# A gated attention block on one core: a new opening order, and x1's transposes a step later

## The chip, the cores and the metric

The kernel runs on one core of a Trainium2 chip. Time is device time in microseconds (us) of the whole launch; the median of three runs of the kernel before is 282.56 us (280.95 to 282.57). One further execution was profiled, and all rows come from it.

## The reference

Inputs are x and ctx, 32 sequences of 128 tokens by 256 channels in f32. Per sequence:

```
x = x + tanh(g_xattn) * attention(layernorm(x), ctx, ctx)     # 16 heads of 16 channels, Wq Wk Wv Wo with biases
x = x + tanh(g_ffn)   * (layernorm(x) @ (ternary(Wf) * mean|Wf|).T)
```

The attention reshapes to (batch, length, heads, 16) and contracts with `bhid,bhjd->bhij` straight from that layout: each token attends over its own 16 heads, so the score matrices are 16 x 16, one per token. Layernorm is (x - mean) / sqrt(var + 1e-5).

## The kernel before, in words

A tile is one sequence (128 tokens on the partitions, 256 channels); four tiles are a group, whose projections are made together with 512 columns. Each engine has its own program, and all are written as loops over steps s; at step s a stage works on tile s - LAG, with LAG: ln1 0, turn 1, project 5, score 13, value 14, out 19, x1t 20, ffn 20. The engines meet by semaphores only, and each does its program strictly in the written order.

- ln1: DVE takes mean and variance of x (L562, L564). POOL makes rstd in small operations on one column (L341 adds epsilon, L343 is the power -0.5, L345 makes -mean * rstd) and writes xn (L348).
- turn: PE transposes xn and ctx of the tile into one PSUM bank (L743). ACT copies the bank rounded to f32r (xc_hi, L449), DVE writes the remainder (xc_lo, L599). Products with both parts make up for the rounding.
- project: six chunks per group (Q, K, V by two halves of 128 channels), two in each of the first two steps of a group and one in each of the others. A chunk is six matmuls of 512 columns (L719). ACT copies it with its bias (L438), and issues its write to a DRAM scratch (L420); two PSUM banks alternate. SP reads it back in another layout (read_q, read_k, read_v, L238 to L268) into q_z, k_z and v_z, which are zero outside their blocks: the fills on POOL (L337, L376 to L380), ACT (L394) and DVE (L497) make these zeros once.
- score: 32 small matmuls (L667), DVE subtracts the row maximum, PE transposes the result (turn_probs, L682) into half of the bank p_tx, ACT makes two exponentials from it (L475).
- value: 32 small matmuls (L699) and DVE divides and transposes (L580 to L593). SP writes four tiles of attention to DRAM (write_attn, L272) and reads them back turned (read_attn, L280), two steps before the first out of the group.
- out: PE multiplies by Wo (L763); DVE adds it to x (x1, L610) and takes statistics (L615, L617); POOL normalizes to x1n as above (L341 to L348).
- x1t: PE transposes x1n into the other half of p_tx (L753), ACT copies it rounded (L461), DVE writes the remainder (L604). ffn: PE multiplies (L781), DVE adds (L555), SP stores.

Within a step PE's order is scores, values, turn, x1t, out, first chunk, turn_probs, second chunk, ffn. ACT's is turn, x1t, copy of the first chunk, exponentials, copy of the second. DVE's is the last ffn's addition, ln1, score, value, turn's remainder, x1t's remainder, out. Since x1t lags out by one step, PE makes x1t(o) right before out(o+1). The steps before 13 hold the weights too: PE transposes them (L650), ACT and DVE split Wq, Wk and Wv into two parts, DVE makes Wf ternary (L533 to L549). SP's order in a step (L287 to L309) is read_attn, loads of x four tiles ahead and of ctx two ahead, store, read_q, read_k, read_v, write_attn; each may wait for its semaphore, and everything behind it then waits as well.

Of the kernel before, what the change touches and what calls it, by code (L numbers as in the profile page):

```python
# [24 lines left out]
LAG = dict(ln1=0, turn=1, project=5, score=13, value=14, out=19, x1t=20, ffn=20)  # L25
# [3 lines left out]
AHEAD = 4  # L29
# [4 lines left out]
def gated_block(nc, x, ctx, g_xattn, g_ffn, wq, bq, wk, bk, wv, bv, wo, bo, wf, out, q_dram, k_dram, v_dram,  # L34
# [11 lines left out]
    STEPS = NT + LAG["ffn"]  # L46

    with ExitStack() as es:  # L48
# [15 lines left out]
        xn = sb("xn", [P, 2, D])  # L64
# [14 lines left out]
        stats = sb("stats", [P, 4, 6])  # L79
        mv = sb("mv", [P, 4, 2])  # L80
        ln_c = sb("ln_c", [P, 4, 3])
        neg_half = sb("neg_half", [P, 1])
# [10 lines left out]
        bo_row = sb("bo_row", [P, D])  # L93
# [16 lines left out]
        bias_loaded = sem("bias_loaded")  # L110
# [4 lines left out]
        nat_written = [sem("q_written"), sem("k_written"), sem("v_written")]  # L115
# [7 lines left out]
        v_zeroed = sem("v_zeroed")  # L123
        const_ready = sem("const_ready")
        dve_const = sem("dve_const")
# [6 lines left out]
        w_ready = sem("w_ready")  # L132
        gates_tanh = sem("gates_tanh")
        bo_ready = sem("bo_ready")
        stats1 = sem("stats1")
        mv1 = sem("mv1")
        stats2 = sem("stats2")
        mv2 = sem("mv2")
        ln1_chain = sem("ln1_chain")
        ln2_chain = sem("ln2_chain")  # L140
# [25 lines left out]
        weights = [wq, wk, wv, wo, wf]  # L166
# [4 lines left out]
        w_bank = [p_value, p_out, p_ffn, p_tx, p_value]  # L171
        q_scale = float(HD) ** -0.5


        def tr_bank(t):
            return p_score if t in (1, 3) else p_tr
# [28 lines left out]
        def _(sp):  # L205
# [7 lines left out]
            def load_c(t):  # L213
                if t >= 4:
                    sp.wait_ge(xc_turned, t - 3)
                sp.dma_start(c_in[:, t % 4, :], ctx[t, :, :]).then_inc(c_loaded[t % 4], 16)
# [4 lines left out]
            def load_biases():  # L221
                for i, b in enumerate((bq, bk, bv)):
                    for c in range(KC):
                        if i < 2:
                            col = b.rearrange("(i c d a) -> c d i a", c=KC, i=HEADS, a=1)[c, :, :, :]
                        else:
                            col = b[c * P:c * P + P].rearrange("(p a) -> p a", a=1)
                        sp.dma_start(bias_col[:, KC * i + c:KC * i + c + 1], col,
                                     allow_slow_non_contiguous=True).then_inc(bias_loaded, 16)
# [8 lines left out]
            def read_q(g):  # L238
                sp.wait_ge(nat_written[0], 32 * (g + 1))
# [8 lines left out]
            def read_k(g):  # L248
                sp.wait_ge(nat_written[1], 32 * (g + 1))
# [10 lines left out]
            def read_v(g):  # L260
                sp.wait_ge(nat_written[2], 32 * (g + 1))
                if g >= 2:
                    sp.wait_ge(value_done, GROUP * (g - 1))
                else:
                    sp.wait_ge(v_zeroed, 6 * (g + 1))
# [21 lines left out]
            def step(s):  # L287
# [7 lines left out]
                if s == 1:  # L295
                    load_gates()
                    load_weight(3)
                    load_weight(4)
# [12 lines left out]
            load_x(0)  # L311
            load_weight(0)
            load_x(1)
            load_x(2)
            load_c(2)
            load_x(3)
            load_c(3)
            load_biases()
            for s in range(STEPS + 1):
                step(s)  # L320
# [4 lines left out]
        def _(pool):  # L325
# [11 lines left out]
            pool.memset(q_z[:, 0, :, :, :], 0.0).then_inc(q_zeroed, 1)  # L337

            def layer_norm(chain, src, dst, slot, t):
                c = ln_c[:, slot, :]  # L340
                nc.gpsimd.tensor_scalar(c[:, 0:1], mv[:, slot, 1:2], LN_EPS, None, ALU.add).then_inc(chain, 1)  # L341
                pool.wait_ge(chain, 3 * t + 1)
                nc.gpsimd.tensor_tensor(c[:, 1:2], c[:, 0:1], neg_half[:, :], ALU.pow).then_inc(chain, 1)  # L343
                pool.wait_ge(chain, 3 * t + 2)
                nc.gpsimd.tensor_scalar(c[:, 2:3], mv[:, slot, 0:1], c[:, 1:2], -1.0, ALU.mult, ALU.mult  # L345
                                        ).then_inc(chain, 1)
                pool.wait_ge(chain, 3 * t + 3)
                return nc.gpsimd.tensor_scalar(dst, src, c[:, 1:2], c[:, 2:3], ALU.mult, ALU.add)  # L348
# [8 lines left out]
            def step(s):  # L357
                t = at(s, "ln1")
                if t is not None:
                    pool.wait_ge(mv1, t + 1)  # L360
                    pool.wait_ge(x_loaded[t % 8], 16 * (t // 8 + 1))
                    if t >= 2:
                        pool.wait_ge(xc_turned, t - 1)
                    layer_norm(ln1_chain, x_all[:, t % SLOTS, :], xn[:, t % 2, :], t % 2, t).then_inc(xn_ready, 1)
                o = at(s, "out")
                if o is not None:
                    pool.wait_ge(mv2, o + 1)
                    pool.wait_ge(x1_ready, o + 1)
                    if o >= 2:
                        pool.wait_ge(x1_turned, o - 1)  # L370
                    layer_norm(ln2_chain, x_all[:, o % SLOTS, :], x1n[:, o % 2, :], 2 + o % 2, o).then_inc(x1n_ready, 1)
                o = s + 2 - LAG["out"]
                if 0 <= o < NT:
                    add_bias(o)
                if s == LAG["project"] + 1:
                    pool.memset(k_z[:, 0, 2:4, :, :], 0.0).then_inc(k_zeroed[0], 1)  # L376
                if s == LAG["project"] + 3:
                    pool.memset(q_z[:, 1, :, :, :], 0.0).then_inc(q_zeroed, 1)
                if s == LAG["project"] + 5:
                    pool.memset(k_z[:, 1, 0:2, :, :], 0.0).then_inc(k_zeroed[1], 1)  # L380

            for s in range(STEPS):
# [3 lines left out]
        def _(act):  # L386
# [3 lines left out]
            def load_weight(i):  # L390
                act.dma_start(w_raw[i], weights[i].rearrange("(c p) d -> p c d", p=P)).then_inc(w_loaded[i], 16)

            def fill_k(slot, half):
                act.activation(k_z[:, slot, 2 * half:2 * half + 2, :, :].rearrange("p b i r -> p (b i r)"),  # L394
                               ones_f[:, 0:1].to_broadcast([P, 2 * HEADS * R]), ACT.Copy, scale=0.0
                               ).then_inc(k_zeroed[slot], 1)

            def weight_hi(i):
                w, scale = ((wq_t, q_scale), (wk_t, 1.0), (wv_t, 1.0))[i]
# [3 lines left out]
                if i < 2:  # L403
# [4 lines left out]
            def weights_of():  # L408
                act.wait_ge(w_transposed, 4)
                act.activation(wo_t[:, :], w_bank[3][:, :], ACT.Copy).then_inc(w_hi, 1)  # L410
                act.wait_ge(gates_loaded, 48)
                act.activation(gates_t[:, :], gates[:, :], ACT.Tanh).then_inc(gates_tanh, 1)
# [417 lines left out]
```

## Time and profile before

| | us |
|---|---|
| median of three runs | 282.56 |
| profiled execution | 280.6 |
| its span, first to last instruction | 278.9 |
| PE busy | 231.7 (83%) |
| DVE, POOL, ACT busy | 178.2, 134.0, 97.3 |

Spans and idle times are those of the profiled execution. A busy PE is not a PE at its peak, since ends of matmuls are modelled. The idle time of an engine costs something only where the chain to the end runs through what it waits for. The granted clock is given as a share of TensorE's full 2.4 GHz.

### The profile page before, as it was taken

How to read it: one execution, taken by the hardware profiler on the slowest of the kernel's cores; microseconds unless marked ns; L12 is line 12 of the kernel's file. 1: busy time of each engine (PE TensorE's matmuls, PEld its weight loads, DVE VectorE, ACT ScalarE, POOL GpSimd, SP SyncE). 2: the span in 40 equal slices, each digit the busy share in tenths (PEclk: the TensorE clock that was granted, in tenths of full speed). 3: DMA queues.
4: the chain of work that ended last, by engine and by line, in shares of the span. 5: the costliest groups of instructions: out<-in, count | busy, mean ns of one | idle time of the engine just before them, and what ended most of it. 6: DMA issues, size and time to landing. Idle time of an engine off the chain costs nothing. (4 is left out here: it accounts for less than half of the span.)

```text
span 278.9 us, 7564 instructions
## 1 busy us (share of the span) xinstructions
PE 231.7 (83%) x2870; PEld 187.9 (67%) x2870; DVE 178.2 (64%) x448; ACT 97.3 (35%) x186; POOL 134.0 (48%) x302
## 2 busy tenths in 40 slices
PE   1597876998897999999999999999886998764652
PEld 1385764886776788778877887788765776643441
DVE  4567586565565866886688667556675778753341
ACT  4355346444442444434433443333321212210100
POOL 7654737423524565565555553433433363534521
PEclk9999599999999999999999999999999799996675
DMA  7569679897697978788977966694965024151001
GB/s 250 128 229 246 183 190 291 230 260 187 178 259 216 217 227 218 194 198 229 242 186 153 259 151 169 158 258 99 210 155 169 21 101 109 40 167 34 28 19 38
DMA packets 89060, 48.09 MB, mean 172 GB/s; under 512 B 71232, under 2 KB 84928, under 8 KB 89024
## 3 DMA queue, kind: packets, MB, share of 16 engines
q1 hardware_dynamic: 38272, 34.23, 43.6%
q10 hardware_dynamic: 50752, 13.37, 21.4%
q8 instruction: 23, 0.38, 0.6%
q14 instruction: 13, 0.11, 0.1%
HBM read 26.61 MB, written 20.97 MB: 171 GB/s over the span
## 5 line engine op out<-in xcount | busy, mean ns | idle before, releaser
L341 POOL TENSOR_SCALAR ln_c<-mv 128x1 f32<-128x1 f32 x64 | 14.5, 226 | 120.1 <-DVE mv L617 85.0
L438 ACT ACTIVATE nat<-p_proj,bias_col 128x512 f32<-128x512 f32 x48 | 33.6, 700 | 44.2 <-PE p_proj L719 44.0
L699 PE MATMUL p_value<-v_z,probs_t 128*32 128x68 f32 x1024 | 36.4, 294 | 6.2 <-ACT probs_t L475 6.2
L343 POOL TENSOR_TENSOR ln_c<-ln_c,neg_half 128x1 f32<-128x1 f32 x64 | 36.4, 568 | 5.3
L763 PE MATMUL p_out<-wo_t,attn_in 128*128 128x256 f32 x128 | 35.4, 402 | 3.2 <-DMA attn_in<-scratch_attn 3.2
L667 PE MATMUL p_score<-k_z,q_z 128*32 128x64 f32 x1024 | 37.0, 297 | 0.0
L475 ACT ACTIVATE probs_t<-p_tx,half_bias 128x256 f32<-128x256 f32 x64 | 26.9, 472 | 26.2 <-PE p_tx L682 13.9
L699 PEld LDWEIGHTS p_value<-v_z,probs_t 128*32 128x32 f32 x1024 | 29.4, 125 | 9.6 <-ACT probs_t L475 9.6
L449 ACT ACTIVATE xc_t<-p_tr 128x512 fp32r<-128x512 f32 x30 | 17.9, 597 | 44.7 <-PE p_tr L743 43.3
L667 PEld LDWEIGHTS p_score<-k_z,q_z 128*32 128x32 f32 x1024 | 28.5, 143 | 5.6 <-issue 2.5
L461 ACT ACTIVATE x_t<-p_tx 128x256 fp32r<-128x256 f32 x32 | 12.2, 382 | 53.3 <-PE p_tx L753 53.3
L555 DVE SCALAR_TENSOR_TENSOR x_all<-p_ffn,scal,x_all 128x256 f32<-128x256 f32 x32 | 15.4, 482 | 20.8 <-PE p_ffn L781 20.2
L719 PE MATMUL p_proj<-xc_t,wv_t 128*128 128x512 f32 x96 | 28.5, 434 | 0.0
L599 DVE TENSOR_TENSOR xc_t<-p_tr,xc_t 128x512 fp32r<-128x512 f32 x30 | 20.3, 677 | 11.0 <-ACT xc_t L449 11.0
L781 PE MATMUL p_ffn<-wf_t,x_t 128*128 128x256 f32 x128 | 26.2, 333 | 1.2 <-DVE x_t L604 0.9
L569 DVE TENSOR_REDUCE row_max<-p_score 128x16 f32<-128x256 f32 x32 | 13.6, 425 | 21.2 <-PE p_score L667 20.3
L763 PEld LDWEIGHTS p_out<-wo_t,attn_in 128*128 128x128 f32 x128 | 23.0, 201 | 5.7 <-DMA attn_in<-scratch_attn 3.7
L719 PE MATMUL p_proj<-xc_t,wq_t 128*128 128x512 f32 x96 | 26.1, 412 | 0.0
L719 PE MATMUL p_proj<-xc_t,wk_t 128*128 128x512 f32 x96 | 25.9, 410 | 0.0
L753 PE MATMUL p_tx<-ident,x1n 128*128 128x128 f32 x64 | 14.1, 303 | 13.8 <-POOL x1n L348 13.6
L743 PE MATMUL p_tr<-ident,xn 128*128 128x128 f32 x60 | 14.3, 323 | 12.6 <-POOL xn L348 12.6
L781 PEld LDWEIGHTS p_ffn<-wf_t,x_t 128*128 128x128 f32 x128 | 21.0, 219 | 4.2 <-DVE x_t L604 3.2
(83 smaller groups left out, 358.7 us busy)
## 6 DMA issues: line engine op xcount, KB each, us to landing
x_all<-in_x SPq DMA_DIRECT2D x32, 128.0 KB, 3.2
scratch_q<-nat ACTq DMA_DIRECT2D x16, 256.0 KB, 4.0
scratch_k<-nat ACTq DMA_DIRECT2D x16, 256.0 KB, 3.4
q_z<-scratch_q SPq DMA_DIRECT2D x16, 256.0 KB, 4.1
scratch_v<-nat ACTq DMA_DIRECT2D x16, 256.0 KB, 3.5
k_z<-scratch_k SPq DMA_DIRECT2D x64, 64.0 KB, 3.2
v_z<-scratch_v SPq DMA_DIRECT2D x32, 128.0 KB, 2.7
scratch_attn<-attn_t SPq DMA_DIRECT2D x8, 512.0 KB, 3.4
```

The lines of the kernel that those rows point to most:

```text
L341: nc.gpsimd.tensor_scalar(c[:, 0:1], mv[:, slot, 1:2], LN_EPS, None, ALU.add).then_inc(chain, 1)
L343: nc.gpsimd.tensor_tensor(c[:, 1:2], c[:, 0:1], neg_half[:, :], ALU.pow).then_inc(chain, 1)
L438: act.activation(to, src, ACT.Identity, bias=bias_col[:, c:c + 1]).then_inc(nat_ready, 1)
L449: act.activation(xc_t[:, g % 2, 0, :, o:o + L], tr_bank(t)[:, :].rearrange("p (b l) -> p b l", b=2 * KC), ACT.Copy).then_inc(xc_hi, 1)
L475: act.activation(probs_t[:, e % 2, :, half, :], p_turn.rearrange("p (k i) -> p k i", i=HEADS), ACT.Exp, bias=half_bias[:, half:half + 1]). ...
L555: dve.scalar_tensor_tensor(out=x_all[:, f % SLOTS, :], in0=p_ffn[:, 0:D], scalar=scal[:, 4:5], in1=x_all[:, f % SLOTS, :], op0=ALU.mult, o ...
L599: dve.tensor_tensor(xc_t[:, g % 2, 1, :, o:o + L], tr_bank(t)[:, :].rearrange("p (b l) -> p b l", b=2 * KC), xc_t[:, g % 2, 0, :, o:o + L] ...
L667: last = pe.matmul(cols[32 * sq:32 * sq + 32, s2, sl, :, :], q_z[:, g % 2, :, :, :].rearrange("p a i r -> p (a i) r")[:, :, r], k_z[:, g % ...
L699: last = pe.matmul(cells[32 * sq:32 * sq + 32, s2, a, :, :], probs_t[:, v % 2, 8 * s2 + 2 * sq + a, :, :].rearrange("p x i -> p (x i)"), v ...
L719: last = pe.matmul(p_proj[i % 2][:, :], w[:, ws, kc, o:o + P], xc_t[:, g % 2, ms, src + kc, :], start=(kc == 0 and (ws, ms) == PARTS[0]), ...
L763: last = pe.matmul(p_out[:, 0:D], attn_in[:, g % 2, kc, q * P:q * P + P], wo_t[:, kc * D:(kc + 1) * D], start=(kc == 0), stop=(kc == KC - 1))
L781: last = pe.matmul(p_ffn[:, 0:D], x1_t[:, f % 2, part, kc * L:(kc + 1) * L], wf_t[:, kc * D:(kc + 1) * D], start=(kc + part == 0), stop=(k ...
```

## The change

The steps before 13 are no longer run by the loops; each engine has a written-out list instead. K and V come first (chunks 0 to 3; Q is 4 and 5, and is read back after V). Eight pair turns each put x or ctx of two tiles into one bank; tiles 8 to 11 are turned singly. Mean, epsilon and power of tiles 0 to 3 and 4 to 7 are done four at a time, and xn is made by (x - mean) * rstd, so that the small operation of L345 is gone. The fills of k_z and of the second v_z, and Wo's ordering, move to POOL. x1t and ffn lag 21 instead of 20; x1t goes ahead of turn on PE and ACT, and its remainder ahead of the attention transpose on DVE. ACT makes the exponentials before it copies chunks. Wf's ternary steps are spread over steps 14 to 17. A gated bias row is made on ACT. The diff, cut to its core:

```diff
-LAG = dict(ln1=0, turn=1, project=5, score=13, value=14, out=19, x1t=20, ffn=20)
+LAG = dict(ln1=0, turn=1, project=5, score=13, value=14, out=19, x1t=21, ffn=21)
+FIRST = LAG["score"]
-AHEAD = 4
+AHEAD = 3
+    OPENED = FIRST - LAG["turn"]
+        PAIRS = (("c", 0), ("c", 2), ("x", 0), ("x", 2), ("c", 4), ("c", 6), ("x", 4), ("x", 6))
...
# SP
-                if n >= 0 and n % GROUP == 3 and n // GROUP < NG:
-                    read_q(n // GROUP)
+                if n >= 2 * GROUP and n % GROUP == 3 and n // GROUP < NG:
                     read_k(n // GROUP)
-                if n >= GROUP and n % GROUP == 0 and n // GROUP <= NG:
+                if n >= 3 * GROUP and n % GROUP == 0 and n // GROUP <= NG:
                     read_v(n // GROUP - 1)
+                    read_q(n // GROUP - 1)
...
# POOL
+            def spreads1(t, n):
...
+                nc.gpsimd.tensor_scalar(var1[:, i:i + n], mv1[:, i:i + n, 1], LN_EPS, None, ALU.add
...
+                nc.gpsimd.tensor_tensor(rstd1[:, i:i + n], var1[:, i:i + n], neg_half[:, 0:n], ALU.pow
...
-                o = s + 2 - LAG["out"]
+                o = s + 4 - LAG["out"]
                 if 0 <= o < NT:
                     add_bias(o)
...
+            fill_k(0, 0)
+            fill_k(0, 1)
+            fill_q(0)
+            spreads1(0, 4)
+            for t in range(4):
+                normal1(t)
+            fill_k(1, 0)
+            order_wo()
+            spreads1(4, 4)
+            for t in range(4, 8):
+                normal1(t)
+            fill_k(1, 1)
+            for t in range(8, 11):
+                spreads1(t, 1)
+                normal1(t)
+            fill_v(1, 0)
+            fill_v(1, 1)
+            fill_q(1)
+            for t in range(11, FIRST):
+                spreads1(t, 1)
+                normal1(t)
...
# ACT, in a step
-                for c in chunks[:1]:
-                    keep_chunk(n // GROUP, c)
...
-                for c in chunks[1:]:
+                for c in chunks:
                     keep_chunk(n // GROUP, c)
# ACT, opening
+            pair_hi(0)
+            weight_hi(0)
+            pair_hi(1)
+            weight_hi(1)
+            keep_chunk(0, 0)
+            keep_chunk(0, 1)
+            weight_hi(2)
+            pair_hi(2)
+            keep_chunk(0, 2)
+            pair_hi(3)
+            keep_chunk(0, 3)
+            pair_hi(4)
+            keep_chunk(0, 4)
+            pair_hi(5)
...
+            pair_hi(7)
+            keep_chunk(1, 2)
+            weights_of()
+            keep_chunk(1, 3)
+            tile_hi(8)
+            keep_chunk(1, 4)
+            tile_hi(9)
...
# DVE, opening
+            fill_v(0, 1)
+            pair_lo(0)
+            weight_lo(0)
+            pair_lo(1)
+            statistics1(0, 4)
+            weight_lo(1)
+            weight_lo(2)
+            scale_q_bias()
+            pair_lo(2)
+            pair_lo(3)
+            masks()
+            ones_v(0)
+            pair_lo(4)
+            statistics1(4, 4)
+            pair_lo(5)
+            pair_lo(6)
+            pair_lo(7)
+            for t in range(8, OPENED):
+                statistics1(t, 1)
+                tile_lo(t)
+            statistics1(OPENED, 1)
+            ones_v(1)
# PE, opening
+            turn_pair(0)
+            turn_weight(0)
+            turn_pair(1)
+            turn_weight(1)
+            project(0, 0)
+            project(0, 1)
+            turn_weight(2)
+            project(0, 2)
+            turn_pair(2)
+            project(0, 3)
+            turn_pair(3)
+            turn_pair(4)
+            project(0, 4)
+            turn_pair(5)
+            project(0, 5)
+            project(1, 0)
+            turn_pair(6)
+            project(1, 1)
+            turn_pair(7)
+            project(1, 2)
...
+            project(1, 3)
+            turn_tile(8)
+            project(1, 4)
+            turn_tile(9)
+            project(1, 5)
+            turn_tile(10)
+            sum_abs()
+            turn_tile(11)
+            for s in range(FIRST, STEPS):
```

## Rows read from the trace of the kernel before

**Rows 1.** Busy time by stretch: us, then busy per engine, clock, DMA share, GB/s.

```profile
0.00:48.69 48.69, 32.44 (x143) 25.45 (x143) 30.42 (x71) 22.87 (x33) 29.03 (x66) 0.93 0.79 217
48.69:242.20 193.51, 180.13 (x2631) 148.44 (x2630) 133.84 (x344) 71.74 (x146) 90.52 (x205) 0.99 0.71 183
242.20:278.90 36.70, 19.16 (x98) 13.99 (x98) 13.90 (x36) 2.69 (x7) 14.45 (x32) 0.69 0.18 58
```

**Rows 2.** Timeline, tile 11's way before step 13: start, length, engine, operation.

```profile
44.02 0.43 DVE L562 BATCH_NORM_STATS2 stats<-x_all 128x6 f32<-128x256 f32 x1
...
45.74 0.26 POOL L345 TENSOR_SCALAR ln_c<-mv,ln_c 128x1 f32<-128x1 f32 x1
...
46.10 0.56 POOL L348 TENSOR_SCALAR xn<-x_all,ln_c 128x256 f32<-128x256 f32 x1
...
46.71 0.44 PE L743 MATMUL p_tr<-ident,xn 128*128 128x128 f32 x2 [2.33 <-POOL xn L348]
...
47.40 0.60 ACT L449 ACTIVATE xc_t<-p_tr 128x512 fp32r<-128x512 f32 x1
...
48.03 0.69 DVE L599 TENSOR_TENSOR xc_t<-p_tr,xc_t 128x512 fp32r<-128x512 f32 x1 [2.24 <-ACT xc_t L449]
...
48.64 0.43 DVE L562 BATCH_NORM_STATS2 stats<-x_all 128x6 f32<-128x256 f32 x1
```

**Rows 3.** POOL's groups by shape: busy us, mean ns, idle before.

```profile
L378 POOL MEMSET q_z<- 128x2048 f32 x1 | 1.8, 1805 | 0.0
```

**Rows 4.** PE's timeline in the opening: projections of twelve and of six matmuls.

```profile
17.38 3.06 PE L719 MATMUL p_proj<-xc_t,wq_t 128*128 128x512 f32 x12
...
30.58 2.91 PE L719 MATMUL p_proj<-xc_t,wv_t 128*128 128x512 f32 x6
```

**Rows 5.** Busy time by stretch, two stretches of the opening, columns of rows 1.

```profile
28.00:30.00 2.00, 1.14 (x6) 0.74 (x5) 0.87 (x3) 1.30 (x4) 1.63 (x5) 0.50 1.11 282
...
44.00:48.00 4.00, 1.67 (x10) 1.16 (x9) 1.70 (x5) 3.37 (x4) 2.69 (x8) 1.00 1.14 280
```

**Rows 6.** Waits of the compute engines: us in total, times, longest.

```profile
PE p_value L699 <- ACT probs_t L475: 6.2, 13, 0.9
```

**Rows 7.** Timeline, step 27: turned scores, a chunk's copy, the two exponentials.

```profile
140.82 0.38 PE L682 MATMUL p_tx<-ident,shifted 128*128 128x128 f32 x2
...
141.02 0.70 ACT L438 ACTIVATE nat<-p_proj,bias_col 128x512 f32<-128x512 f32 x1 [1.60 <-PE p_proj L719]
...
142.22 0.84 ACT L475 ACTIVATE probs_t<-p_tx,half_bias 128x256 f32<-128x256 f32 x2 [0.50 <-ACT nat L438]
```

**Rows 8.** Waits of SP's DMA queue, columns of rows 6.

```profile
SPq L267 <- DMA scratch_v<-nat: 15.0, 8, 5.2
```

**Rows 9.** Timeline, steps 38 and 39: two waits of PE.

```profile
209.40 0.41 PE L682 MATMUL p_tx<-ident,shifted 128*128 128x128 f32 x2 [0.51 <-DVE x_t L604]
...
215.03 1.64 PE L763 MATMUL p_out<-wo_t,attn_in 128*128 128x256 f32 x4 [2.22 <-DMA attn_in<-scratch_attn]
```

**Rows 10.** Timeline, the last steps: attention's two transfers and tiles 26 to 31.

```profile
244.82 0.33 SPq L272 DMA_DIRECT2D scratch_attn<-attn_t  x1
...
247.43 1.00 SPq L280 DMA_DIRECT2D attn_in<-scratch_attn  x2
...
248.37 0.44 PE L753 MATMUL p_tx<-ident,x1n 128*128 128x128 f32 x2 [2.43 <-POOL x1n L348]
...
249.71 0.48 DVE L610 SCALAR_TENSOR_TENSOR x_all<-p_out,gates_t,x_all 128x256 f32<-128x256 f32 x1
...
249.73 1.22 PE L781 MATMUL p_ffn<-wf_t,x_t 128*128 128x256 f32 x4
...
252.91 0.69 PE L753 MATMUL p_tx<-ident,x1n 128*128 128x128 f32 x2 [1.95 <-POOL x1n L348]
...
253.39 1.91 PE L763 MATMUL p_out<-wo_t,attn_in 128*128 128x256 f32 x4
...
269.02 1.03 PE L763 MATMUL p_out<-wo_t,attn_in 128*128 128x256 f32 x4
```

More of the change, by code:

```diff
@@ L336, in _, with fill_q @@
                                pattern=[[16, 8]], channel_multiplier=-1).then_inc(const_ready, 1)
[L337 to L348, printed above, removed]
+            def fill_q(slot):
+                pool.memset(q_z[:, slot, :, :, :], 0.0).then_inc(q_zeroed, 1)
@@ new lines, in statistics1 @@
+            def statistics1(t, n):
+                for u in range(t, t + n):
+                    dve.wait_ge(x_loaded[u % 8], 16 * (u // 8 + 1))
+                    if u >= 4:
+                        dve.wait_ge(mv1_done, u - 3)
+                    dve.bn_stats(stats1[:, u % 4, :], x_all[:, u % SLOTS, :]).then_inc(stats1_done, 1)
+                dve.wait_ge(stats1_done, t + n)
+                for u in range(t, t + n):
+                    if u >= 4:
+                        dve.wait_ge(xn_ready, u - 3)
+                    dve.bn_aggr(mv1[:, u % 4, :], stats1[:, u % 4, :]).then_inc(mv1_done, 1)
@@ new lines, in pair_lo @@
+            def pair_lo(j):
+                what, t = PAIRS[j]
+                b = 0 if what == "x" else KC
+                dve.wait_ge(xc_hi, j + 1)
+                part = [xc_t[:, t // GROUP, i, b:b + KC, t % GROUP * L:t % GROUP * L + 2 * L].rearrange(
+                    "p k (t l) -> p k t l", t=2) for i in range(2)]
+                dve.tensor_tensor(part[1], pair_bank(j)[:, :].rearrange("p (t k l) -> p k t l", t=2, k=KC),
+                                  part[0].bitcast(F32), ALU.subtract).then_inc(xc_lo, 1)
@@ L585, in step @@
                                       ALU.mult).then_inc(attn_kept, 1)
+                o = at(s, "x1t")
+                if o is not None:
+                    dve.wait_ge(x1_hi, o + 1)
+                    dve.tensor_tensor(x1_t[:, o % 2, 1, :], p_x1t, x1_t[:, o % 2, 0, :].bitcast(F32),
+                                      ALU.subtract).then_inc(x1_lo, 1)
+                if v is not None:
                     g = v // GROUP
@@ L722, in project, with turn_pair, turn_tile, sum_abs @@
                 last.then_inc(projected, 1)
+            def turn_pair(j):
+                what, t = PAIRS[j]
+                if j == 0:
+                    pe.wait_ge(const_ready, 4)
+                if j >= 2:
+                    pe.wait_ge(xc_lo, j - 1)
+                for u in range(t, t + 2):
+                    if what == "x":
+                        pe.wait_ge(xn_ready, u + 1)
+                        src = xn[:, u % 4, :]
+                    else:
+                        pe.wait_ge(c_loaded[u % 4], 16 * (u // 4 + 1))
+                        src = c_in[:, u % 4, :]
+                    for kc in range(KC):
+                        o = (u - t) * KC * L + kc * L
+                        last = pe.transpose(pair_bank(j)[:, o:o + L], src[:, kc * P:kc * P + P], ident[:, :])
+                last.then_inc(xc_turned, 1)
+            def turn_tile(t):
+                pe.wait_ge(xn_ready, t + 1)
+                pe.wait_ge(c_loaded[t % 4], 16 * (t // 4 + 1))
+                pe.wait_ge(xc_lo, t - 1 if t < OPENED else t)
+                for i in range(2 * KC):
+                    src = xn[:, t % 4, i * P:i * P + P] if i < KC else c_in[:, t % 4, (i - KC) * P:(i - KC) * P + P]
+                    last = pe.transpose(tr_bank(t)[:, i * L:(i + 1) * L], src, ident[:, :])
+                last.then_inc(xc_turned, 1)
+            def sum_abs():
+                pe.wait_ge(abs_summed, 1)
+                pe.wait_ge(ones_ready, 1)
+                pe.wait_ge(w_hi, 4)
+                pe.matmul(p_out[:, 0:1], ones_f[:, :], scal[:, 0:1], start=True, stop=True).then_inc(abs_total, 1)
             def step(s):
@@ L754, in step @@
                     last.then_inc(x1_turned, 1)
+                t = at(s, "turn")
+                if t is not None:
+                    turn_tile(t)
                 o = at(s, "out")
```

460 lines of the change are left out of this document (247 added, 213 removed).

## The prediction

> **What bounds the kernel now.** I read busy time by stretch first: it cuts the span of 278.9 us into an opening of 48.69 us up to the first scores (step 13), a middle of 193.5 us, and a tail of 36.7 us from the last values matmul (step 45, 242.2) to the end [rows 1]. In the middle PE works 180 of 193.5 us, so nothing but a PE wait is worth money there. In the opening PE works 32.4 of 48.7 us and in the tail 19.2 of 36.7: both are chains of latency. The timelines of those two stretches, the list of waits and SP's waits then give the prices. The reader is to see three things. A tile's way through DVE, POOL, PE, ACT and DVE takes 4.62 us (44.02 to 48.64), and in the kernel before it is hidden only because DVE takes the next tile's statistics before the last tile's remainder [rows 2]. In the middle PE waits 13 times, 6.2 us in all, for exponentials [rows 6]. In the tail PE stands 2 to 2.4 us in every step at the transposes of x1n, because out(o+1) sits behind x1t(o) on PE and x1t(o) needs the whole normalization of out(o) [rows 10].
>
> **The opening.** The new order does tiles 0 to 7 in pairs, nine of the twelve projections among them, and then tiles 8 to 11 singly. I worked the four queues down in their written order with durations from rows: an ACT copy of a pair 0.60 and a remainder on DVE 0.69 (these are the 512-wide forms of [rows 2]), a chunk's copy with its transfer 1.2 until ACT is free again (141.02 to 142.22, [rows 7]), a projection 1.5 at full clock (12 matmuls in 3.06, [rows 4]), four statistics about 2.4 (0.43 each and their aggregates, [rows 2]), a POOL fill 1.8 [rows 3]. With first data at about 4 us (an estimate) the milestones come out as follows: first projection 8.4, statistics of x 0 to 3 done 10.5, their xn 12 to 13.7, the fourth pair's remainder 18.5, statistics of x 4 to 7 from 20.4 to 22.8 (DVE does them ahead of pair 5's remainder, so projection (1,0) waits until 23.5), pair 7's remainder 29.6. Bounds: ACT alone needs 8 pair copies, 3 weight copies and 8 chunk copies, 11 x 0.60 + 8 x 1.2 = 16.2 from about 5, so 21 at the least; with every one of the nine projections at half clock (six matmuls 2.91 instead of 1.5) it is nearer 40. I take 29.6, which has ACT and DVE alternating as the order is written.
>
> Then comes what the change adds without saying so. On DVE the loop over tiles 8 to 11 is statistics(t), remainder(t). The remainder waits for ACT, that for PE's turn of tile t, that for xn(t), that for statistics(t): the next statistics stand behind all of it. Each tile therefore pays the whole way of [rows 2], 4.62 less the 0.36 (45.74 to 46.10) of the small POOL operation that the change drops: 4.26 us. Tiles 8, 9, 10 take 12.8 us, with 0.4 for ACT's weight work ahead of tile 8's copy. On POOL three fills are queued between xn(10) and the spread of tile 11, 3 x 1.8 = 5.4 (a V fill is a little longer); about 2.6 us of that lie beside the rest of tile 10's way, some 3 us don't. Tile 11 takes 4.26. So tile 11's remainder, for which scores(0) waits, ends at 29.6 + 13.2 + 3 + 4.26 = 50.0 instead of 48.7. PE's projections of group 1 fit into the gaps of the loop. In step 13 the turn of tile 12 waits again, since its statistics also come after tile 11's remainder: its xn is ready 2.3 us after the first scores start, when PE was ready after 1.1. **Step 14 starts 2.6 us later than before.**
>
> Costed at nothing: Wo's ordering on POOL (no row; it lies between xn(3) at 13.7 and the statistics at 22.8, beside one fill, and would have to take over 5 us to show); DVE's four ternary parts, moved to steps 14 to 17, where DVE has over 2 us a step free (133.8 of 193.5 busy, [rows 1]); SP's longer list, whose group 0 reads, by the same working, are issued by 28 and whose group 1 reads are issued before step 13; the load of x a step later (three steps of about 6 us still cover it); the bias addition two steps earlier (POOL is half idle in the middle).
>
> **The middle.** ACT now does both exponentials before it copies chunks. In step 27 the turned scores start at 140.82, the copy runs first, the exponentials start only at 142.22 [rows 7]; free of the copy they need 0.84 and about half a microsecond of hand-over (an estimate) after the turn starts, and PE's work up to the values (ffn and scores, or scores alone) is about that long. So each of the 13 waits nearly goes. I count 0.76 for step 16, and 3.6 for the nine between steps 20 and 36; the ones in steps 17, 37 and 45 are worth nothing, since out(0), out(20) and out(28) wait for a transfer right behind. What is late next: a single chunk's copy, and with it its write, comes 1.1 us later. SP's reads of the last-written chunk already wait for that write in all 8 groups (15.0 us, [rows 8]), and the write of attention is queued behind them. Q takes V's place there with two reads instead of four. I put out(0) and out(20) 1.0 us later (between 0 and 2), as out(20) waited 2.22 us for this already [rows 9]; no other out waits for it in the kernel before, and I assume that the slack there holds. In steps 40 to 44 the turn of the scores waits 0.51 for x1's remainder [rows 9]; DVE now does that ahead of the attention transpose. Between 0 and 0.5, I take 0.3 x 5 = 1.5. Sum: +2.6 - 0.76 + 1.0 - 3.6 + 1.0 - 1.5 = -1.3 at the last values.
>
> **The tail.** Let T be the start of the last values (242.2 before). x1t two steps behind means out(o+1) no longer waits for out(o)'s normalization. Now attention's own way is late: its write started at T + 2.6 and its reads at T + 5.2 [rows 10]. The DVE remainder now goes first (0.45), and the reads need some 3 us to land (the write took 2.6), so out(28) can start at T + 9 to 10.5, against T + 11.2. I take 9.8. From there to out(31) are three steps. A step is now x1t to ffn 1.36 (248.37 to 249.73), plus ffn and the next turn: 2.1 at full clock, 3.0 at half (out 1.91), DVE's five operations 2.1 to 2.5; I take 2.5, so 7.6 with x1's normalization of out(28) at times in front. Before they took 269.02 - 253.39 = 15.6. From out(31) the chain is unchanged but for the 0.36: 9.5 instead of 9.9. End: T + 9.8 + 7.6 + 9.5 = T + 26.9 instead of T + 36.7, a gain of 9.8 (7 to 12). The extra step costs nothing, for it runs inside that chain.
>
> **Sum.** -1.3 - 9.8 = -11.1. The profiled execution took 280.6 us (span 278.9), the median of the runs is 282.56: span 267.8, profiled run 269.5, median 271.5.
>
> **Clock.** The granted clock was 0.50 (the level of 1.2 GHz) in 28 to 30, where PE worked 1.14 of 2.00 us, and 1.00 (2.4 GHz) in 44 to 48, although PE worked only 1.67 of 4.00 [rows 5]. The new loop leaves PE about as idle as that second stretch, so I keep full clock. The Trainium skill, TensorE: Matmul & The Clock Gate, Part 1, holds that the slow level is the default and that activity releases it; by that rule the sparse loop would end at half clock. The trace bears the rule out in 28 to 30 and not in 44 to 48.
>
> **The rivals.** *The opening is as short as it looks* (0.14): pairs finish near ACT's bound of 21, 8.6 us sooner, the loop following: 263. For it: ACT has no other work. Against: DVE's statistics and POOL's spreads stand between. *The tail gives half* (0.18): attention lands as late as before, T + 11.2, and PE's clock stays at half (0.69 on average now, [rows 1]), steps of 3.0 and an end of 10.4: T + 31, a gain of 6, 275.5. *The clock stays at half through the opening* (0.12, one half of it in full and one half in part), the rival on the other side: nine projections pay 1.4 more each (12.6), four turns 0.45 (1.8), and step 13, by estimate 4.7 us of PE work, 4.7 more: +19, which gives 290.5; it turns the sign only from 11 us on, that is, if eight or more projections are slow and on the path. In part, with half of that, the change comes out even, near 281. For it: PE starts cold and sparse. Against: [rows 4] show full clock from 17.4 on. *The change doesn't do what it says*, in that nothing is gained by the second step of delay, would need x1t still to wait for x1n; the order on PE rules that out, 0.02, and it lies in the even case.
>
> **The numbers.** Forecast 0.54, short opening 0.14, half a tail 0.18, even 0.08 (0.06 of the clock in part and the 0.02), slow clock in full 0.06. The range 262 to 278 takes in the first three with the bounds of the opening and of out(28). About 1% is what a measurement of this kernel tells from no change: faster 0.86, within 0.08, slower 0.06.
>
> **What would show it.** In the changed kernel's timeline: statistics of tiles 8, 9, 10 some 4.3 us apart and three fills before tile 11; first scores near 50; no waits for exponentials beyond 0.1 us; out(0) waiting 2 us or more for attention; PE steps of 2.1 to 3 us after out(28), which itself waits for a transfer. I am wrong if the first scores come before 45 or after 55, or if steps after out(28) still stand for x1n.

## The result, and the profile after

Median 274.97 us (274.58 to 276.03, four runs) against 282.56 before: ratio 0.974 (95% interval 0.969 to 0.980). The forecast was 271.5, from 262 to 278. The profiled execution took 275.06 and lies at its median; its span is 273.3, where the sum had 267.8. So the span shows 5.5 us missing, the median 3.5: the execution profiled before lay 2.0 under its own median. Some executions of any of these kernels come out longer, with a lower granted clock; the times and ratios leave them out, and say how many executions remain where that is fewer than four.

Busy time by stretch, cut as in [rows 1], at the first scores and the last values; the columns are stretch, length, busy time of each engine, granted clock, DMA:

```profile
core 0: us, PE busy (x) PEld busy (x) DVE busy (x) ACT busy (x) POOL busy (x), PEclk, DMA share, GB/s
0.00:54.63 54.63, 32.62 (x143) 24.32 (x143) 20.55 (x54) 20.24 (x34) 36.71 (x43) 0.87 0.81 220
54.63:244.92 190.29, 180.08 (x2624) 150.43 (x2624) 134.66 (x354) 71.03 (x144) 111.95 (x164) 0.97 0.66 178
244.92:273.30 28.38, 17.71 (x104) 12.91 (x104) 14.33 (x39) 3.07 (x8) 16.28 (x24) 0.81 0.25 79
```

The opening is 5.9 us longer (54.63 for 48.69), the middle 3.2 shorter (190.29 for 193.51), the tail 8.3 shorter (28.38 for 36.70). PE's busy time in the opening is the same (32.6 for 32.4): nearly all of the 5.9 is waiting. POOL's busy time there is 36.7 us, and its timeline says where; it answers to [rows 2, 3]:

```profile
start us, us, engine line op out<-in xcount [idle before <-releaser]
...
37.96 1.23 POOL L425 TENSOR_SCALAR xn<-x_all,mv,rstd 128x256 f32<-128x256 f32 x1 [0.20 <-POOL rstd L416]
...
44.16 3.76 POOL L402 MEMSET v_z<- 128x2176 f32 x2
47.86 1.81 POOL L396 MEMSET q_z<- 128x2048 f32 x1
49.64 0.23 POOL L413 TENSOR_SCALAR var<-mv 128x1 f32<-128x1 f32 x1
```

And PE over the same stretch, to the second scores:

```profile
34.21 0.44 PE L910 MATMUL p_tr<-ident,xn 128*128 128x128 f32 x2 [0.84 <-POOL xn L425]
...
39.24 0.44 PE L910 MATMUL p_score<-ident,xn 128*128 128x128 f32 x2 [2.99 <-POOL xn L425]
...
44.27 0.69 PE L910 MATMUL p_tr<-ident,xn 128*128 128x128 f32 x2 [2.46 <-POOL xn L425]
...
52.01 0.69 PE L910 MATMUL p_score<-ident,xn 128*128 128x128 f32 x2 [6.41 <-POOL xn L425]
...
54.63 1.15 PE L826 MATMUL p_score<-k_z,q_z 128*32 128x64 f32 x32 [1.50 <-DVE xc_t L707]
57.50 0.69 PE L910 MATMUL p_tr<-ident,xn 128*128 128x128 f32 x2 [1.71 <-POOL xn L425]
...
58.26 2.91 PE L881 MATMUL p_proj<-xc_t,wk_t 128*128 128x512 f32 x6
```

The turns of tiles 8 to 11 are 5.03, 5.03 and 7.74 apart; on POOL the three fills stand between the normalization of tile 10 (42.98) and the small operations of tile 11 (49.64). The new POOL form of the normalization takes 1.23, where the mult-add form took 0.56 in the kernel before. The clock, in the columns of the first fence, falls while this runs, where in the sparse stretch of [rows 5] it had stayed:

```profile
34.00:41.00 7.00, 3.81 (x19) 2.96 (x20) 1.64 (x4) 1.98 (x4) 2.19 (x4) 0.97 0.99 271
41.00:48.00 7.00, 2.14 (x8) 1.33 (x7) 1.98 (x6) 1.88 (x4) 5.82 (x6) 0.50 0.23 56
48.00:54.60 6.60, 1.11 (x4) 0.71 (x5) 0.81 (x2) 0.60 (x1) 3.67 (x4) 0.50 0.80 206
...
58.00:61.00 3.00, 3.00 (x10) 2.31 (x9) 1.21 (x3) 0.60 (x1) 1.84 (x4) 0.50 0.29 87
61.00:64.00 3.00, 3.00 (x53) 2.46 (x55) 0.06 (x1) 2.07 (x4) 1.75 (x2) 0.99 0.08 19
```

From 41 to 61 the granted clock is 0.50, the level of 1.2 GHz. Before it fell PE had stood 2.99 us (36.25 to 39.24) within a stretch in which it worked 3.81 of 7; before it rose, PE had worked 3.00 of 3.00. Step 13's first projection takes 2.91 at this level, and the next one, behind the rise, 1.64. The rule of the Trainium skill weighed in the prediction (TensorE: Matmul & The Clock Gate, Part 1: the slow level is the default, and activity releases it) agrees with this stretch: the sparse loop ended at the slow level, and the work from 58 on was followed by the fast one.

PE's waits, most costly first (total, times, longest), against [rows 6, 9]:

```profile
PE p_out L949 <- DMA attn_in<-scratch_attn: 9.8, 3, 3.5
PE p_score L910 <- POOL xn L425: 9.4, 2, 6.4
PE p_tr L910 <- POOL xn L425: 5.0, 3, 2.5
...
PE p_value L858 <- ACT probs_t L579: 0.4, 1, 0.4
```

The waits for exponentials have gone but for the last values, which still wait 0.45; the waits for attention have grown, out(0) to 3.43 and out(20) to 3.50, and out(28) waits 2.86. A long wait is paid twice here:

```profile
94.32 1.27 PE L949 MATMUL p_out<-wo_t,attn_in 128*128 128x256 f32 x4 [3.43 <-DMA attn_in<-scratch_attn]
95.10 3.05 PE L881 MATMUL p_proj<-xc_t,wq_t 128*128 128x512 f32 x6
```

Behind the 3.43 us in which PE stands, the granted clock falls to 0.53 in 95 to 98, and the projection of step 19 takes 3.05 us. In the run below with ACT's order undone, PE stands 1.40 at the same place, the clock stays at 1.00, and the projection takes 1.75. The tail on PE, against [rows 10]:

```profile
254.56 2.07 PE L949 MATMUL p_out<-wo_t,attn_in 128*128 128x256 f32 x4 [2.86 <-DMA attn_in<-scratch_attn]
...
260.30 0.44 PE L934 MATMUL p_tx<-ident,x1n 128*128 128x128 f32 x2 [0.44 <-POOL x1n L439]
...
263.05 0.44 PE L934 MATMUL p_tx<-ident,x1n 128*128 128x128 f32 x2 [0.63 <-POOL x1n L439]
263.32 1.03 PE L949 MATMUL p_out<-wo_t,attn_in 128*128 128x256 f32 x4
...
269.38 1.22 PE L967 MATMUL p_ffn<-wf_t,x_t 128*128 128x256 f32 x4 [0.93 <-DVE x_t L743]
```

out(28) starts 9.64 behind the last values, out(31) 8.76 behind that, and the end comes 9.98 later.

### The profile page after: what moved, and what is told of

Same layout as the page of the kernel before. It is cut to its first block, busy times and chain, and to the rows that moved or that the text cites. A ratio compares the mean times of both kernels' runs of the same rounds, so it can differ in the third digit from the quotient of the medians.

```text
span 273.3 us, 7525 instructions
## 1 busy us (share of the span) xinstructions
PE 230.4 (84%) x2870; PEld 187.7 (69%) x2870; DVE 169.5 (62%) x444; ACT 94.3 (35%) x186; POOL 164.9 (60%) x231
## 4 chain that ended last, share of the span: by engine, by line
PE 64%; DMA 12%; POOL 8%; issue 4%; DVE 4%; ACT 3%; SPq 3%; ACTq 0%; POOLq 0%; DVEq 0%
PE p_proj L881 21%; PE p_score L826 10%; PE p_value L858 9%; PE p_out L949 8%; DMA scratch_attn<-attn_t 5%; PE p_ffn L967 5%; DMA attn_in<-scratch_attn 4%; PE p_tr L910 4%; PE p_tx L934 4%; POOL xn L425 3%; PE p_tx L839 3%; DMA attn_t<-in_L_xattn_wv_w 2%; POOL rstd L416 1%; DMA scratch_q<-nat 1%; POOL v_z L402 1%
## 5 line engine op out<-in xcount | busy, mean ns | idle before, releaser
L439 POOL TENSOR_SCALAR x1n<-x_all,mv,rstd 128x256 f32<-128x256 f32 x32 | 39.7, 1241 | 6.4 <-POOL rstd L433 6.2
L425 POOL TENSOR_SCALAR xn<-x_all,mv,rstd 128x256 f32<-128x256 f32 x32 | 39.4, 1236 | 5.2 <-POOL rstd L416 5.2
L431 POOL TENSOR_SCALAR var<-mv 128x1 f32<-128x1 f32 x32 | 7.4, 232 | 56.7 <-DVE mv L768 56.7
L881 PE MATMUL p_proj<-xc_t,wk_t 128*128 128x512 f32 x96 | 29.7, 454 | 0.8 <-DVE xc_t L701 0.8
L881 PE MATMUL p_proj<-xc_t,wq_t 128*128 128x512 f32 x96 | 29.1, 441 | 1.0 <-issue 1.0
L881 PE MATMUL p_proj<-xc_t,wv_t 128*128 128x512 f32 x96 | 26.6, 413 | 0.0
L967 PE MATMUL p_ffn<-wf_t,x_t 128*128 128x256 f32 x128 | 24.2, 314 | 2.3 <-DVE x_t L743 2.1
L446 POOL TENSOR_TENSOR x_all<-x_all,bo_gated 128x256 f32<-128x256 f32 x32 | 23.6, 738 | 0.0
L413 POOL TENSOR_SCALAR var<-mv 128x1 f32<-128x1 f32 (+1 forms) x26 | 6.1, 234 | 28.8 <-DVE mv L693 28.8
L881 PEld LDWEIGHTS p_proj<-xc_t,wk_t 128*128 128x128 f32 x96 | 19.7, 215 | 5.5 <-DVE xc_t L701 1.2
```

Of the source, the lines that this page charges most:

```text
L425: nc.gpsimd.tensor_scalar(xn[:, i, :], x_all[:, t % SLOTS, :], mv1[:, i, 0:1], rstd1[:, i:i + 1], ALU.subtract, ALU.mult).then_inc(xn_read ...
L439: nc.gpsimd.tensor_scalar(x1n[:, i, :], x_all[:, o % SLOTS, :], mv2[:, i, 0:1], rstd2[:, i:i + 1], ALU.subtract, ALU.mult).then_inc(x1n_re ...
L446: nc.gpsimd.tensor_tensor(x_all[:, o % SLOTS, :], x_all[:, o % SLOTS, :], bo_gated[:, :], ALU.add).then_inc(bias_added, 1)
L881: last = pe.matmul(p_proj[i % 2][:, :], w[:, ws, kc, o:o + P], xc_t[:, g % 2, ms, src + kc, :], start=(kc == 0 and (ws, ms) == PARTS[0]), ...
L967: last = pe.matmul(p_ffn[:, 0:D], x1_t[:, f % 2, part, kc * L:(kc + 1) * L], wf_t[:, kc * D:(kc + 1) * D], start=(kc + part == 0), stop=(k ...
```

## The experiments

Theory: the second step of delay gives the tail, ACT's new order gives the middle, and the opening costs time because its last four tiles go one after the other, with the fills in between and a dearer POOL operation. Rival: the opening is limited elsewhere (clock, transfers). Times are medians; a ratio is to the kernel before, run in turns on the same chip, and since the chips differ between experiments, ratios compare better than times. Not tested alone were the pairs, the later reads of Q, the place of x1's remainder on DVE and the spread ternary steps. Code is shortened where it shows `...`.

**The second step of delay alone**, in the kernel before (x is loaded three steps ahead instead of four with it, and the loads of tile 3 move into the loop):

```diff
-LAG = dict(..., out=19, x1t=20, ffn=20)
+LAG = dict(..., out=19, x1t=21, ffn=21)
-AHEAD = 4
+AHEAD = 3
...
-            load_x(3)
-            load_c(3)
```

> The kernel before with one part of the change alone: x1t and ffn lag 21 instead of 20 (and x loaded three steps ahead instead of four, which the longer life of x needs). My theory: the tail from the last values to the end falls from 36.7 us to about 28.5, the middle stays within 1 us, so about 274.5 us against 282.6. The rival, that attention's transfer sets the tail whatever the lag: not more than 3 us gained, about 280.

273.91 us, ratio 0.959 (0.951 to 0.967). First scores 50.14, middle 193.48, tail 27.98:

```profile
243.62:271.60 27.98, 18.32 (x104) 13.81 (x104) 14.14 (x38) 3.07 (x8) 14.52 (x32) 0.76 0.26 81
```

This part of the change gains more than the whole of it, though the intervals nearly touch (0.951 to 0.967 against 0.969 to 0.980). The rest, then, adds nothing in sum. The tail is 8.7 us shorter, the middle unchanged (193.51 before).

**The delay undone** in the changed kernel:

```diff
-LAG = dict(..., out=19, x1t=21, ffn=21)
+LAG = dict(..., out=19, x1t=20, ffn=20)
```

> The changed kernel with x1t and ffn one step behind out again (LAG 20). Theory: the shorter tail is the second step of delay and nothing else, so only the tail and PE's ends of steps change: first scores at 54 to 55 as in the changed kernel, last values near 245 (one ffn fewer is queued, nothing else), the tail from the last values 35 to 37 instead of 28.4, PE standing 2 us or more at the transposes of x1n again; time about 8 above the changed kernel, 282 to 284. Rival (the tail came from the remainder ahead of the attention transpose on DVE or from the exponentials): the tail stays at 28 to 31 and the time at 275 to 278.

293.0 (two executions, 291.2 and 294.75), ratio 1.033 (1.022 to 1.045): 9 above the theory's upper end, far above the rival's. The profiled execution took 296.5 (span 294.8), longer than these two, so its rows tell where PE stands rather than how much the time differs. Tail 42.96, middle 197.15. PE's waits and one step of its tail:

```profile
PE p_tx L934 <- POOL x1n L439: 24.4, 14, 3.2
```

```profile
283.40 0.69 PE L934 MATMUL p_tx<-ident,x1n 128*128 128x128 f32 x2 [2.80 <-POOL x1n L439]
...
289.45 0.44 PE L934 MATMUL p_tx<-ident,x1n 128*128 128x128 f32 x2 [2.80 <-POOL x1n L439]
```

The edit kept x1t ahead of the turn on PE and the dearer normalization. With one step of delay PE stands for x1n again: 6.05 a step in the tail (283.40 to 289.45) instead of 5.2 before [rows 10], and 0.89 in each of steps 40 to 44. How much of it each of the two kept parts makes was not separated. Parts of a change have no price of their own here: the delay is worth 7.3 of span in the kernel before (278.9 to 271.6) and 16 to 20 in the changed one (273.3 against spans of 289.5 and 293.0 in the two executions).

**ACT's order alone**, in the kernel before:

```diff
-                for c in chunks[:1]:
-                    keep_chunk(n // GROUP, c)
                 e = at(s, "score")
...
-                for c in chunks[1:]:
+                for c in chunks:
                     keep_chunk(n // GROUP, c)
```

> The kernel before with ACT's exponentials ahead of the chunk copies, nothing else. My theory: PE's 13 waits for exponentials (6.2 us) fall below 1 us, but 1 to 2 us of that come back as longer waits of out(0) and out(20) for attention, since the last chunk's write is later; the middle falls from 193.5 to about 189.5, so about 278.5 us. The rival, that the waits only move to the transfers: within 1 us of 282.6.

280.04, one execution, beside 283.1 (281.33 to 284.86, five executions) for the kernel before on the same chip: its time decides nothing. Its profile does in part: from step 14 to the last values 186.70 (54.45 to 241.15) instead of 188.85, the waits for exponentials 0.5 instead of 6.2, the waits for attention 7.2 instead of 3.2. So the waits for the transfer grew by 4.0 where 5.7 went.

**ACT's order undone** in the changed kernel:

```diff
+                for c in chunks[:1]:
+                    keep_chunk(n // GROUP, c)
                 e = at(s, "score")
...
-                for c in chunks:
+                for c in chunks[1:]:
                     keep_chunk(n // GROUP, c)
```

> The changed kernel with ACT copying a step's first chunk ahead of the exponentials again, as the kernel before does; everything else as changed. Theory: the waits for exponentials come back (6 us in all), the waits for attention shrink by 3 to 4 (out(0) to 1.0 to 1.6, out(20) to 2.1 to 2.3), so the middle is 2 us longer and the time 276 to 278. Rival (the exponentials first are worth nothing or less, all of it going into attention's transfer): 272 to 275, the same as the changed kernel or less.

280.8 (six executions), ratio 0.993 (0.988 to 0.998), where the changed kernel has 0.974; the span is 5.3 longer (278.6). Its waits:

```profile
PE p_out L951 <- DMA attn_in<-scratch_attn: 7.7, 3, 3.4
PE p_value L860 <- ACT probs_t L581: 6.8, 13, 0.9
```

From step 14 (63.17) to the last values (250.19) 187.02 instead of 182.20. The rival falls: in the changed kernel the exponentials first are worth 4.8 of PE's time net. Exponentials' waits return with 6.4, out(0) waits 1.40 instead of 3.43. By the starts of the scores the 4.8 divide so: up to step 21 the exponentials first lose 0.5, since what they win in steps 16 and 17 goes into out(0)'s wait and the slow projection behind it; from there to step 37 they win 4.8, in step 37 0.5, and behind it nothing. One expectation was missed: out(20) waits 3.36 with the copies first as well, where 2.1 to 2.3 was expected. In the changed kernel something other than the exponentials makes that wait longer; what, stays open.

**Statistics one tile ahead** in the opening's loop:

```diff
-            for t in range(8, OPENED):
-                statistics1(t, 1)
-                tile_lo(t)
-            statistics1(OPENED, 1)
+            statistics1(8, 1)
+            for t in range(8, OPENED):
+                statistics1(t + 1, 1)
+                tile_lo(t)
```

> The changed kernel with one swap on DVE: the statistics of tiles 9 to 12 each go ahead of the remainder of the tile before. My theory, that the opening's cost is the tile way of 5.0 us paid one after the other: the turns of tiles 8, 9, 10 come about 2.5 us apart, the first scores fall from 54.6 to about 48.5 with POOL's three fills still in the way, and step 13 loses its wait of 1.7 us: about 268 us against 275. The rival, that POOL's fills alone hold tile 11 and set the end of the opening: 3 us or less gained, about 272.

266.5 (two executions), ratio 0.941 (0.933 to 0.950). The turns:

```profile
34.14 0.44 PE L910 MATMUL p_tr<-ident,xn 128*128 128x128 f32 x2 [0.85 <-POOL xn L425]
36.44 0.44 PE L910 MATMUL p_score<-ident,xn 128*128 128x128 f32 x2 [0.24 <-POOL xn L425]
39.16 0.44 PE L910 MATMUL p_tr<-ident,xn 128*128 128x128 f32 x2 [0.67 <-POOL xn L425]
46.90 0.69 PE L910 MATMUL p_score<-ident,xn 128*128 128x128 f32 x2 [6.97 <-POOL xn L425]
49.52 1.15 PE L826 MATMUL p_score<-k_z,q_z 128*32 128x64 f32 x32 [1.51 <-DVE xc_t L707]
50.61 0.69 PE L910 MATMUL p_tr<-ident,xn 128*128 128x128 f32 x2
```

2.30 and 2.72 apart instead of 5.03; the fills then hold tile 11 alone. The turn of tile 12 no longer waits. First scores 5.1 sooner, last values 8.5 sooner (236.40): the order of the statistics on DVE made the loop serial, and the rival falls.

**One fill behind each of tiles 8, 9 and 10** instead of three before tile 11:

```diff
             for t in range(8, 11):
                 spreads1(t, 1)
                 normal1(t)
-            fill_v(1, 0)
-            fill_v(1, 1)
-            fill_q(1)
+                (lambda: fill_v(1, 0), lambda: fill_v(1, 1), lambda: fill_q(1))[t - 8]()
```

> The changed kernel with POOL's three fills spread one each behind tiles 8, 9 and 10 instead of all three behind tile 10. My theory: the 7.7 us between the turns of tiles 10 and 11 fall to the 5.0 us of the others, since POOL idles 2.7 us in each; the first scores come 2.7 us earlier, about 272 us against 275. The rival, that the fills are hidden anyway: no change.

271.5 (two executions), ratio 0.951 (0.940 to 0.963), first scores at 51.45, 3.2 sooner: the 3 us that the prediction gave the fills.

**The kernel before's form of the normalization**, x * rstd + (-mean * rstd), and **a third form**, (x + (-mean)) * rstd, each with its small operation ahead (the code is shortened to its calls and operands):

```diff
-tensor_scalar(xn, x, mean, rstd, ALU.subtract, ALU.mult)
+tensor_scalar(shift, mean, rstd, -1.0, ALU.mult, ALU.mult)
+tensor_scalar(xn, x, rstd, shift, ALU.mult, ALU.add)
# and in the third form
+tensor_scalar(shift, mean, -1.0, None, ALU.mult)
+tensor_scalar(xn, x, shift, rstd, ALU.add, ALU.mult)
```

> The changed kernel with the normalization as x * rstd + (-mean * rstd) again, with its small POOL operation, for x and x1. My theory, that the form (x - mean) * rstd is what takes 1.24 us on POOL where the old one took 0.56: the old form takes 0.56 again here, tiles 8 to 11 are 4.7 us apart instead of 5.0, tiles 4 to 7 are normalized about 1.3 us sooner, the first scores come 2 to 3 us earlier, and the whole takes about 272 us against 275. The rival, that POOL is slow from contention in the changed kernel: 1.2 us per tile in either form and 276 or more.

> The changed kernel with the sign of the mean turned by a small POOL operation and the normalization as (x + (-mean)) * rstd. It tells what in (x - mean) * rstd takes 1.24 us. Theory A, the subtraction: the operation takes 0.56 as the (mult, add) form does. Theory B, the order (a sum first, a product behind): it stays at 1.24. Time not decisive: 273 to 276.

Mult-add: 274.0 (three executions), ratio 0.968 (0.959 to 0.977). Tiles 8 to 10 are 4.71 and 4.70 apart, first scores 52.63, tail 26.95. Add-mult: 277.65 in its only execution, which decides nothing. POOL's groups (line, shapes, busy time, mean ns), of the changed kernel, of the one and of the other:

```profile
L439 POOL TENSOR_SCALAR x1n<-x_all,mv,rstd 128x256 f32<-128x256 f32 x32 | 39.7, 1241 | 6.4 <-POOL rstd L433 6.2 <-DVE x_all L761 0.2
```

```profile
L449 POOL TENSOR_SCALAR x1n<-x_all,rstd,shift 128x256 f32<-128x256 f32 x32 | 18.0, 563 | 3.2
```

```profile
L449 POOL TENSOR_SCALAR x1n<-x_all,shift,rstd 128x256 f32<-128x256 f32 x32 | 18.0, 561 | 3.3
```

A sum or a product first makes no difference; the subtraction does, 1.24 for 0.56. That it stays at 0.56 in the changed kernel rules out contention there. But the 2.0 won at the first scores are gone at the last values (245.05 for 244.92), with a granted clock of 0.95 instead of 0.97 in the middle. They go in steps 13 (0.5), 19 (1.1) and 39 (0.4), in which PE stands long and then works at the slow level: out(0) waits 3.77 instead of 3.43 and takes 2.07 instead of 1.27, and step 13's second projection takes 2.39 instead of 1.64.

**The write of attention ahead of the reads** on SP:

```diff
+                if 0 <= a < NT and a % GROUP == GROUP - 1:
+                    write_attn(a // GROUP)
                 n = s - LAG["project"]
                 if n >= 2 * GROUP and n % GROUP == 3 and n // GROUP < NG:
                     read_k(n // GROUP)
...
-                if 0 <= a < NT and a % GROUP == GROUP - 1:
-                    write_attn(a // GROUP)
```

> The changed kernel with SP's write of attention ahead of the reads of K, V and Q in a step, instead of behind them. My theory, that out(0) and out(20) wait 3.4 and 3.5 us because that write is queued behind reads that wait for the last chunk's write, and then shares the DMA engines with them: both waits fall below 1.5 us, the middle by 4 to 6 us, about 270 us against 275. The rival, that the round trip itself is the wait: each falls by less than 1 us.

272.76, ratio 0.955 (0.948 to 0.962). SP's queue in steps 17 and 37 (start, time of issue):

```profile
80.88 0.33 SPq L303 DMA_DIRECT2D scratch_attn<-attn_t  x1
...
84.65 2.25 SPq L311 DMA_DIRECT2D attn_in<-scratch_attn  x2
...
207.55 0.34 SPq L303 DMA_DIRECT2D scratch_attn<-attn_t  x1
...
211.33 1.40 SPq L311 DMA_DIRECT2D attn_in<-scratch_attn  x2
```

And in step 17 of the changed kernel:

```profile
82.89 0.58 SPq L303 DMA_DIRECT2D scratch_attn<-attn_t  x1
89.00 1.16 SPq L311 DMA_DIRECT2D attn_in<-scratch_attn  x2
```

Write to read is 3.8 us in both steps; in the changed kernel it was 6.1 in step 17 and 4.6 in step 37 (211.92 to 216.49). out(0) waits 1.96 instead of 3.43, out(20) 3.49 as in the changed kernel: there the reads are issued at 211.33, right behind those of V and Q, and out(20) starts only at 218.24, 6.9 later instead of 4.0 (216.49 to 220.47). The wait has moved from the write to the read; why the reads take longer was not tested. The theory had both waits below 1.5 and the middle 4 to 6 shorter: the middle is 1.9 shorter (188.44 for 190.29).

**All four together**: statistics ahead, mult-add, write first, and the three fills moved out of the loop, one on POOL, two on DVE (the edit of the fills; the others are as above):

```diff
             order_wo()
+            fill_q(1)
             spreads1(4, 4)
...
-            fill_v(1, 0)
-            fill_v(1, 1)
-            fill_q(1)
...
             pair_lo(5)
+            fill_v(1, 0)
+            fill_v(1, 1)
             pair_lo(6)
```

> The changed kernel with four repairs together: statistics of the next tile ahead of the remainder, x * rstd + (-mean * rstd) on POOL, the write of attention ahead of the reads, and the fills out of the way (Q's on POOL behind Wo's ordering, V's two on DVE while it waits for pair 6). From the single runs: first scores 54.6 - 5.1 (statistics, measured) - 5.6 (fills) - 2.0 (form, measured), about 42; middle shorter by about 5; tail by 1. About 259 us against 275. The rival, that PE or ACT then bounds the opening at about 46 and the transfers give the rest back: about 264.

256.02 (254.58 to 258.02), ratio 0.898 (0.889 to 0.908), faster than both kernels:

```profile
0.00:42.30 42.30, 29.39 (x142) 22.48 (x143) 25.07 (x59) 20.22 (x34) 29.45 (x57) 1.00 0.95 257
42.30:226.81 184.51, 178.36 (x2624) 149.30 (x2624) 134.46 (x351) 70.88 (x144) 91.59 (x206) 0.98 0.72 190
```

The first scores come 6.4 sooner than in the kernel before; the granted clock of the opening is 1.00, and PE works there 29.4 of 42.3 us. The middle is 5.8 shorter than in the changed kernel, the tail 1.4 (26.99).

## Why the prediction was right, and where it was off

**The sign and the sum.** Faster, inside the range, and in the main for the reasons given; but three terms were mis-sized, and it was luck that their errors offset each other. Against the sum in spans: step 14 came 6.8 later than said, the stretch from there to the last values was 2.8 shorter, the tail 1.5 longer; 5.5 together. The prediction's own signs were mixed. The loop, the fills and out(0)'s wait showed as said; the first scores at 54.63 lie just inside its limit of 55; and two steps behind out(28) still stand for x1n (0.44 and 0.63), which it had called a sign of being wrong.

**The opening (+2.6 at step 14, measured +9.4: 53.36 to 62.72).** The loop, the fills and their place were right, as the runs with the statistics ahead and with the fills apart show. The term that was mis-sized was 4.26 a tile: it dropped the small operation's 0.36 and left the normalization at its old price, though its form was changed with it. The form costs 0.68 more, a tile 5.03. From pair 7's remainder to the first scores the sum had 20.4 (29.6 to 50.0); it took 23.5 (31.17 to 54.63), of which 4 x 0.68 = 2.7. Pair 7's remainder was 1.6 late as well; with mult-add the turn of tile 8 comes 1.1 sooner (33.08 for 34.21), so the form made most of this too. The other 2.1 lie in step 13, which took 8.09 (4.67 before; forecast 6.0): turn(12) starts 2.87 behind the first scores, where 2.3 was said, and it and the first projection (2.91 instead of 1.64) run at half clock.

**The clock.** "I keep full clock" was wrong from tile 10 on. Nor did its ground, full clock from 17.4 on, hold in the prediction's own rows: six matmuls take 2.91 at 30.58 [rows 4], with a granted clock of 0.50 in 28 to 30 [rows 5]. The rival of half clock came true in part, and at a small price. The first two projections ran slowly, 5.17 for twelve matmuls at 8.57 against 3.06 in [rows 4] (the column of the granted clock reads 1.00 there, so the length tells it), but the statistics of tiles 4 to 7 were done at 22.6 even so, as forecast. The projections after them ran at full clock up to 39.66; then the turns of tiles 10 to 12 and the first projection of step 13 paid. What no part of the prediction had is the fall behind out(0)'s wait in the middle.

**The middle (-3.9 from step 14 on, measured -6.7).** The exponentials' waits went, as said, but their price was read too low. In the kernel before and in the changed one (scores, then values, of one step):

```profile
120.94 1.15 PE L667 MATMUL p_score<-k_z,q_z 128*32 128x64 f32 x32
122.45 1.13 PE L699 MATMUL p_value<-v_z,probs_t 128*32 128x68 f32 x32 [0.36 <-ACT probs_t L475]
```

```profile
129.66 1.15 PE L826 MATMUL p_score<-k_z,q_z 128*32 128x64 f32 x32
130.62 1.14 PE L858 MATMUL p_value<-v_z,probs_t 128*32 128x68 f32 x32
```

A wait listed with 0.36 puts the start off by 0.55 (1.51 for 0.96), since without it the values start 0.19 ahead of the modelled end of the scores. From step 20 to 37, where the sum had -3.6 for nine waits, the steps are 5.7 shorter (107.37 for 113.05). Another 0.7 of that is the delay's: step 20 holds no ffn now, and with the delay alone it takes 6.14 instead of 6.84. From step 14 to 20 the change costs 2.0, where the sum had 0.2: attention's waits grew by 2.41 at out(0) and 1.28 at out(20), where 1.0 each was taken and 2 was the bound, and out(0)'s brought the slow projection with it. From step 37 to the last values it gains 3.0, where the sum had 0.5: steps 40 to 44 are 4.32 apart instead of 4.76, 2.2 in all, where 1.5 was said, and steps 37 and 38 are shorter by 1.0 and 0.5, taken at nothing. One reading was off without harm: 59.7 us free on DVE in 32 steps are 1.9 a step, not over 2; PE waits for nothing in steps 14 to 17, where the ternary parts went.

**The tail (-9.8, measured -8.3).** T + 9.64 for out(28) was right (9.8). The three steps took 8.76 instead of 7.6: the first runs at half clock (2.07 for out(28)), and two wait 0.44 and 0.63 for x1n. From out(31) to the end it took 9.98 instead of 9.5, again with the normalization at its old price. With mult-add the two waits are 0.23 and 0.52, so the form makes only part of them; the three steps take 7.93, the end 9.36, and the tail is 26.95, the 26.9 of the sum.

**The rivals.** The short opening fell. Half a tail names nearly the right time (275.5) by the wrong way: attention landed at T + 9.6, not at 11.2. That the delay does nothing fell with the first two runs.

## What to carry to other kernels

Price an operation by its form, not by its name: dropping a small operation by folding it into the next one pays only if the next one keeps its time. In a loop across engines look at which engine starts tile t+1 ahead of finishing tile t; the order of two calls there was worth 8.4 us of span. Price a wait by the starts of the operations around it, not by its entry in the list of waits alone. And test each part by itself: here the delay alone gave the whole gain, and the parts that lost were cheap to mend.

## What the runs showed of the hardware

- On POOL, 128x256 f32 with two per-partition operands: subtract-mult 1.24 us, mult-add 0.56, add-mult 0.56.
- The power on POOL took 1.05 us on four columns and 0.57 on one; four tiles at a time save more than half (1.05 for 4 x 0.57).
- The write of four tiles of attention (512 KB) was followed by its reads 6.1 us (step 17) and 4.6 us (step 37) later when six reads were issued just ahead of it, and 3.8 in both when they were issued behind it.
- Behind a stand of PE of 3.43 us the granted clock fell, and six matmuls of 512 columns took 3.05 us; behind a stand of 1.40 at the same place they took 1.75.
- The first twelve such matmuls of the changed kernel took 5.17 us, though the column of the granted clock reads 1.00 there.
